# A scan kernel with experts: softmax of two chunks at once, ScalarE reading TensorE's part of z in PSUM, one more score group on ScalarE, and the last stage folded into the main block

### What is the reference?

```python
def _combine(left, right, W):
    q = left.reshape(B, T, LANES, hd)
    k = right.reshape(B, T, LANES, hd)
    v = ((left + right) @ W).reshape(B, T, LANES, hd)
    scores = jnp.einsum('btld,btmd->btlm', q, k) * hd ** (-0.5)
    att = jax.nn.softmax(scores, axis=-1)
    z = jnp.einsum('btlm,btmd->btld', att, v)
    denom = (1.0 + jnp.arange(LANES, dtype=z.dtype))[None, None, :, None]
    z = _rms_norm(z) / denom
    return left + z.reshape(B, T, C)
...
U, _, Vt = jnp.linalg.svd(W_scan_raw, full_matrices=False)
W = U @ Vt
q = x @ W_up.T
v = x @ W_v.T
q = _pscan2(q, W, identity)          # d = 1, 2, 4, ... 2048
Y = q * v @ W_proj.T
...
# experts: 2 shared, 16 routed (top 4 by softmax gate), each gelu(xn @ up.T) * gate @ down.T
x = x + scan(xn) + experts(xn)
```

### What does the change do?

- **Softmax by pairs.** The scores of chunks u+2 and u+3 share one tile, and maximum, shift, Exp, sum, reciprocal and share run once for both, in odd rounds. The products run one chunk further ahead (u+4).
- **z from PSUM.** ACT no longer copies TensorE's tile of z; it squares and scales it from `Z_BANK`, with the epsilon set in the column beside each lane. The bank is free for the next `first_lane` once these four rows are scaled (`z_pe_scaled`), and scale does them first.
- **PE's order in a round.** Now `down`, `turn` (second half of u+3), `values`, `first_lane`, `other_lanes`, in round 0 `token_values`, then `turn` (first half of u+4) and `up`; before it was `down`, `first_lane`, `turn`, `other_lanes`, `values`, `token_values`, `turn`, `up`.
- **Scores.** ACT sums 15 groups of 64 products where it summed 12, and DVE's reduction covers 33 where it covered 36.
- **Experts.** Two of them in each round with u % 4 below 3; Gelu and Exp are ordered so that the ACT table is loaded in odd rounds alone.
- **Last stage.** It is in the same block as the scan: its first loads of v and of the partial sums go out during the last rounds, and the state of the last step is not stored to DRAM.

```diff
+ACT_LANES = 1
...
-        score = [nb(f"score{j}", [P, GL, LANES]) for j in range(2)]
-        s_max = [nb(f"s_max{j}", [P, GL]) for j in range(2)]
-        s_exp = [nb(f"s_exp{j}", [P, GL, LANES]) for j in range(2)]
-        s_sum = [nb(f"s_sum{j}", [P, GL]) for j in range(2)]
...
-        z_pe = ps[Z_BANK][:, 0:C].rearrange("p (l d) -> p l d", l=LANES)
-        DVE_ROWS = (G - ACT_TILES) * LANES
-
...
+        z_pe = ps[Z_BANK].rearrange("p (l d) -> p l d", l=LANES)
+        PROD_ROWS = (G - ACT_TILES) * LANES
+        DVE_ROWS = PROD_ROWS - ACT_LANES
...
+        UP_ROUNDS = [u for u in range(UNROLL) if u % 4 != 3]
+        assert 2 * len(UP_ROUNDS) == N_EXP
...
+        def softmax_of(i, u):
+
+            return UNROLL // 2 * i + (u + 1) // 2
...
-                    wait_past(pe, z_pe_copied, UNROLL * i + u)
+                    wait_past(pe, z_pe_scaled, UNROLL * i + u)
                     for k in range(KC):
...
+                    if not last or u + 3 < UNROLL:
+                        turn(i, u + 3, 1)
+                    if not last or u + 2 < UNROLL:
+                        values(i, u + 2)
                     if not last or u + 1 < UNROLL:
                         first_lane(i, u + 1)
-                    if not last or u + 3 < UNROLL:
-                        turn(i, u + 3, 1)
-                    if not last or u + 1 < UNROLL:
                         other_lanes(i, u + 1)
-                    if not last or u + 2 < UNROLL:
-                        values(i, u + 2)
                     if u == 0:
                         token_values(i)
                     if not last or u + 4 < UNROLL:
                         turn(i, u + 4, 0)
                     for e in experts_of(u):
                         up(i, e)
+                    if u == UNROLL - 1:
+                        for e in experts_of(u - 1):
+                            down(i, e)
 
                 pe.sem_inc(both_turned, 2)
+                pe.sem_inc(y_ready, 1)
                 pe.wait_ge(w_split, 1)
+                pe.wait_ge(eps_set, 2)
                 for u in range(3):
-                    if u == 2:
...
-                        ins = nc.scalar.activation(o, o, ACT.Copy,
-                                                   accum_out=score[u % 2][:, DVE_ROWS + j // MD, 1 + j % MD:2 + j % MD])
+                        nc.scalar.activation(o, o, ACT.Copy,
+                                             accum_out=score[:, u % 2, PROD_ROWS + j // MD, 1 + j % MD:2 + j % MD])
+                    act.wait_ge(prod_ready, UNROLL * i + u + 1)
+                    for j in range(DVE_ROWS * MD, PROD_ROWS * MD):
+                        o = prod[:, j, :]
+                        ins = nc.scalar.activation(o, o, ACT.Copy, accum_out=score[:, u % 2, j // MD, 1 + j % MD:2 + j % MD])
                     ins.then_inc(score_act, 1)
...
-                    act.wait_ge(score_shifted, UNROLL * i + u + 1)
-                    nc.scalar.activation(s_exp[u % 2][:, :, :], s_exp[u % 2][:, :, :], ACT.Exp, scale=HD ** -0.5).then_inc(score_exp, 1)
+                    act.wait_ge(score_shifted, softmax_of(i, u) + 1)
+                    nc.scalar.activation(s_exp[:, :, :, :], s_exp[:, :, :, :], ACT.Exp, scale=HD ** -0.5).then_inc(score_exp, 1)
...
                 def square(i, u):
 
 
                     n = UNROLL * i + u
                     wait_past(act, sq_done, n)
-                    act.wait_ge(z_pe_ready, n + 1)
-                    act.wait_ge(left_free, n + LEFTS - 1)
-                    nc.scalar.copy(z[u % 2][:, Z_DVE:GL, 0:HD], z_pe).then_inc(z_pe_copied, 1)
                     act.wait_ge(z_ready, n + 1)
                     for j in range(GL):
                         if j == Z_DVE:
-                            act.wait_ge(z_pe_copied, n + 1)
-                        ins = nc.scalar.activation(z_sq[:, j, :], z[u % 2][:, j, :], ACT.Square,
+                            act.wait_ge(z_pe_ready, n + 1)
+                        row = z[u % 2][:, j, :] if j < Z_DVE else z_pe[:, j - Z_DVE, 0:HD + 1]
+                        ins = nc.scalar.activation(z_sq[:, j, :], row, ACT.Square,
                                                    scale=(1 + j % LANES) * HD ** -0.5, accum_out=ms[u % 2][:, j:j + 1])
                     ins.then_inc(sq_done, 1)
 
                 def scale(i, u):
                     act.wait_ge(rms_ready, UNROLL * i + u + 1)
-                    for j in range(GL):
+                    act.wait_ge(left_free, UNROLL * i + u + LEFTS - 1)
+                    for j in range(Z_DVE, GL):
+                        ins = nc.scalar.activation(z[u % 2][:, j, 0:HD], z_pe[:, j - Z_DVE, 0:HD], ACT.Copy, scale=r_rms[u % 2][:, j:j + 1])
+                    ins.then_inc(z_pe_scaled, 1)
+                    for j in range(Z_DVE):
                         ins = nc.scalar.activation(z[u % 2][:, j, 0:HD], z[u % 2][:, j, 0:HD], ACT.Copy, scale=r_rms[u % 2][:, j:j + 1])
                     ins.then_inc(z_scaled, 1)
...
                     act.wait_ge(v_formed, i + 1)
                     for h in range(2):
-                        ins = nc.scalar.copy(exp_x[:, 2 * h:2 * h + 2, :].rearrange("p g c -> p (g c)"), ps[H[h]][:, :])
+                        ins = nc.scalar.copy(hidden[1][:, h, :], ps[H[h]][:, :])
                     ins.then_inc(v_copied, 1)
...
+                    if UP_ROUNDS[e // 2] == 1:
+                        act.wait_ge(v_stored, 16 * i + 16)
...
+                    if u % 4 == 1:
                         exp(i, u + 2)
                     for e in experts_of(u - 1):
                         gelu(i, e)
-                    if not u % 2 and (not last or u + 2 < UNROLL):
+                    if u % 4 == 3 and (not last or u + 2 < UNROLL):
                         exp(i, u + 2)
                     if not last or u + 3 < UNROLL:
                         copy_turned(i, u + 3, 1)
-                    if not last or u + 3 < UNROLL:
-                        sum_scores(i, u + 3)
+                    if not last or u + 4 < UNROLL:
+                        sum_scores(i, u + 4)
+                    if last and u == UNROLL - 1:
+                        act.wait_ge(proj_turned, 1)
+                        nc.scalar.copy(proj_t, ps[QT_BANKS[0][0]][:, :].rearrange("p (k c) -> p k c", k=KC)).then_inc(proj_copied, 1)
+                        copy_product(0, 0)
...
                     products(prod, 0, G - ACT_TILES, u).then_inc(prod_ready, 1)
 
                 def sum_scores(i, u):
                     n = UNROLL * i + u
...
-                def largest(i, u):
-                    n = UNROLL * i + u
+                def largest(i, u, alone=False):
+                    n = UNROLL * i + u + (0 if alone else 1)
                     dve.wait_ge(score_raw, n + 1)
                     dve.wait_ge(score_act, n + 1)
-                    nc.vector.tensor_reduce(s_max[u % 2][:, :], score[u % 2][:, :, :], AX_X, ALU.max).then_inc(score_max, 1)
...
+                        dve.wait_ge(score_raw, 1 if start else n + 3)
+                        dve.wait_ge(score_act, 1 if start else n + 3)
...
                     dve.wait_ge(hidden_ready, N_EXP * i + e + 1)
-                    nc.vector.tensor_tensor(hidden_of(e)[:, :], ps[H[e % 2]][:, :], gate_all[r % GATES][:, :],
+                    nc.vector.tensor_tensor(hidden_of(e), ps[H[e % 2]][:, :], gate_all[r % GATES],
                                             ALU.mult).then_inc(gated_ready, 1)
 
                 def add_experts(i):
 
                     dve.wait_ge(ex_loaded, 16 * i + 16)
-                    dve.wait_ge(y_ready, i + 1)
+                    dve.wait_ge(y_ready, i + 2)
                     for h in range(2):
                         o = exp_x[:, 2 * h:2 * h + 2, :].rearrange("p g c -> p (g c)")
                         ins = nc.vector.tensor_tensor(o, o, ps[Y[h]][:, :], ALU.add)
                     ins.then_inc(part_ready, 1)
 
                 def a_round(i, u, last):
-                    mixes, shifts, scores = (not last or u + ahead < UNROLL for ahead in (1, 2, 3))
+                    mixes, scores = (not last or u + ahead < UNROLL for ahead in (1, 4))
+                    shares = u % 2 == 1 and (not last or u + 2 < UNROLL)
                     if mixes:
                         weigh(i, u + 1, last)
-                    if shifts:
-                        largest(i, u + 2)
+                    if shares:
+                        largest(i, u + 2, last and u + 3 == UNROLL)
                     if mixes:
                         add_first(i, u + 1)
                         add_pairs(i, u + 1)
-                    if shifts:
+                    if shares:
                         shift(i, u + 2)
...
-        def out_chunks(eng, a_chunk):
-
-            with eng.Fori(0, OUT_BODIES - 1) as i:
-                for u in range(OUT_UNROLL):
-                    a_chunk(i, u, False)
-            for u in range(OUT_UNROLL):
-                a_chunk(OUT_BODIES - 1, u, True)
-
```

(113 more changed lines are left out.)

318 lines of the change are left out of this document (149 added, 169 removed).

### What does the profiler show before the change?

How to read it: one execution, slowest core, us unless ns; L and a number is a source line. 1 busy time by engine, 2 the same in 40 slices (tenths; PEclk the granted TensorE clock), 3 DMA queues, 4 the chain that set the end, 5 groups by cost and what they waited for, 6 DMA issues and landing times. The chain is left out here.

```text
span 3056.4 us, 57259 instructions
## 1 busy us (share of the span) xinstructions
PE 2694.6 (88%) x11580; PEld 2055.5 (67%) x11580; DVE 2849.0 (93%) x3568; ACT 2753.7 (90%) x15241; POOL 1927.5 (63%) x813
## 2 busy tenths in 40 slices
PE   8967989889998989898989989898989899898967
PEld 7855766666676666666666766676766667676656
DVE  6769999999999999999999999999999999999932
ACT  3337999999999999999999999999999999999951
POOL 1025676676667666666766676676666666766643
PEclk9988999999999999999999999999999999999989
DMA  6662343433435343443434343443434343434326
GB/s 219 195 178 73 92 130 104 117 117 96 130 81 145 87 131 104 115 120 103 129 90 136 85 134 97 117 118 107 124 104 118 97 127 98 130 99 122 91 102 239
DMA packets 129346, 366.72 MB, mean 120 GB/s; under 512 B 19760, under 2 KB 24128, under 8 KB 129088
## 3 DMA queue, kind: packets, MB, share of 16 engines
q1 hardware_dynamic: 123968, 347.17, 40.2%
q10 hardware_dynamic: 5120, 17.30, 1.4%
HBM read 216.02 MB, written 148.37 MB: 119 GB/s over the span
## 5 line engine op out<-in xcount | busy, mean ns | idle before, releaser
L721 POOL TENSOR_TENSOR r_rms<-ms,neg_half 128x16 f32<-128x16 f32 x192 | 653.8, 3405 | 419.3 <-ACT z_sq L915 419.3
L922 ACT ACTIVATE z<-z,r_rms 128x64 f32<-128x64 f32 x3072 | 753.2, 339 | 6.0 <-POOL r_rms L721 6.0
L915 ACT ACTIVATE z_sq<-z 128x65 bf16<-128x65 f32 x3072 | 741.3, 256 | 0.0
L811 PE MATMUL ps<-w_scan,both_t 128*128 128x256 f32 x3072 | 700.2, 381 | 0.7 <-ACT both_t L887 0.7
L1043 DVE TENSOR_TENSOR prod<-ps,s_exp 128x1536 f32<-128x1536 f32 x384 | 656.8, 1751 | 13.7 <-PE ps L811 7.5
L811 PEld LDWEIGHTS ps<-w_scan,both_t 128*128 128x128 f32 x3072 | 588.9, 192 | 82.7 <-ACT both_t L887 1.1
L915 ACT ACTIVATION_READ_ACCUMULATOR z_sq<-z 128x1 f32 x3072 | 611.8, 199 | 0.0
L833 PE MATMUL ps<-exp_xt,up_t 128*128 128x512 f32 x1152 | 557.2, 627 | 22.5 <-ACT exp_x L929 21.1
L895 ACT ACTIVATE prod_act<-prod_act 128x64 f32<-128x64 f32 x2304 | 553.2, 248 | 13.1 <-DVE prod_act L976 13.1
L730 POOL TENSOR_TENSOR both<-left,X 128x1024 f32<-128x1024 f32 x192 | 453.1, 2360 | 133.1 <-issue 81.7
L846 PE MATMUL ps<-down_t,hidden 128*128 128x256 f32 x2304 | 523.4, 379 | 0.0
(11 more groups left out here) (118 smaller groups left out, 3191.4 us busy)
## 6 DMA issues: line engine op xcount, KB each, us to landing
state<-X SPq DMA_DIRECT2D x404, 256.0 KB, 3.3
left<-state SPq DMA_DIRECT2D x384, 256.0 KB, 3.8
gate_all<-gate_dram SPq DMA_DIRECT2D x256, 256.0 KB, 4.4
xnt_dram<-xn_t ACTq DMA_DIRECT2D x16, 512.0 KB, 4.7
state<-ident_rows SPq DMA_DIRECT2D x16, 512.0 KB, 5.2
exp_xt<-xnt_dram SPq DMA_DIRECT2D x16, 512.0 KB, 4.6
v_dram<-exp_x SPq DMA_DIRECT2D x16, 512.0 KB, 4.6
exp_x<-in_L_attn_x_dram SPq DMA_DIRECT2D x16, 512.0 KB, 4.9
```

The costliest lines, as they stand in the source:

```text
L721: pool.tensor_tensor(r_rms[u % 2][:, :], ms[u % 2][:, :], neg_half[:, :], ALU.pow).then_inc(rms_ready, 1)
L811: mm = pe.matmul(ps[V_BANKS[t // 2]][:, (t % 2) * C:(t % 2 + 1) * C], both_t[u % 3][:, k, t * P:(t + 1) * P], w_scan[:, k, :], start=(k == ...
L915: ins = nc.scalar.activation(z_sq[:, j, :], z[u % 2][:, j, :], ACT.Square, scale=(1 + j % LANES) * HD ** -0.5, accum_out=ms[u % 2][:, j:j ...
L922: ins = nc.scalar.activation(z[u % 2][:, j, 0:HD], z[u % 2][:, j, 0:HD], ACT.Copy, scale=r_rms[u % 2][:, j:j + 1])
```

### What were the times without the change?

| | |
|---|---|
| median of 3 runs | 3055.73 us (3055.1 to 3060.49) |
| profiled execution, its own time | 3058.17 us, span 3056.4 us |
| busy: PE, DVE, ACT, POOL | 2694.6, 2849.0, 2753.7, 1927.5 us |
| span 1000 to 1600 us: busy PE, DVE, ACT, POOL | 539.0, 595.4, 592.8, 415.7 us |
| granted TensorE clock there | 0.97 of full speed |
| span 2960 to 3056 us (last block): busy PE, DVE, ACT | 73.6, 20.6, 16.1 us |
| DMA in 2960 to 3056 us | 227 GB/s, share 0.64 |

### What was expected?

ACT alone was taken to set the scan's pace, with a new ACT-PE loop adding 5 us net a body, 80 us over 16 bodies; 3056 + 80 - 25 was given as 3110 us, range 3000 to 3155 us.

### Faster or slower?

New time over old: 1.1047, so slower.

The changed kernel takes 3376.64 us (median of 4 runs, 3375.18 to 3378.25) against 3055.51 us before: a ratio of 1.1047, 95% interval 1.1028 to 1.1066, so 321 us slower.

A forecast was written before the change was run, and what follows sets the result against it.

The forecast's parts named there:

- That the kernel gets slower: Whole kernel: 3110 us forecast against 3056 us before; slower given a chance of 0.63.
- PE's lag would be absorbed: Scan: lag absorbed and PSUM reads much under 245 ns, round 0.2 us shorter, 3000 us; faster by over 0.2% given 0.32.
- That VectorE's work falls by half a us a round, and ScalarE's hardly changes: Scan rounds: DVE saves 0.2 us by 33 groups, perhaps 0.3 us by pairs; ACT perhaps 0.1 us lower.
- the three terms given: ACT, each round: three scores add 3 x 0.245 us; z copy gives back about 0.3 us, fewer table loads 0.4 us.
- The new loop of ACT and PE: Scan: `first_lane` waits until ACT has scaled the bank, 1 us after scale begins; ACT's next copy waits for PE.
- PE's way from the scaled bank to the end of the next turn: Scan round: lanes and a turn 2.7 us, `up` 3.6, `down` 3.6, next turn 0.6, about 10.2 us before ACT copies.
- how long ACT waits in all: Scan: ACT's waits of about 2, 0.6 and, in round 0, 3 us come to 11 us a body.
- What was taken off the waits: Scan: lighter ACT work, present idle time and cheaper PSUM reads bring 11 us a body to 5 us net.
- The last stage: End of kernel: starts earlier and stores less, about 25 us off, estimated from its 96 us at 227 GB/s.

### Why the prediction had the direction right and the size wrong

**The main cause.** ScalarE (ACT) now reads TensorE's (PE's) tile of z out of PSUM twice, with the power -0.5 on GpSimd between, so the bank is held until ACT has scaled its rows. PE's next `first_lane` waits for that in every round (400 us of the 2400 us between 400 and 2800 us, 16 us before). What PE does behind it (first and other lanes, a turn, `up`, `down`, the next turn) is what ACT waits for before it can sum scores and scale again. With the old copy put back alone, and all the rest of the change in place, the kernel took 3086.7 us instead of 3376.6 us: 290 of the 321 us.

**That the kernel gets slower.** The forecast was 3110 us, at most 3155; it took 3376.6 us. The prediction gave the slower side 0.63, for the right reason, the new loop; that PE's lag would be absorbed, its way to 3000 us, did not happen.

**That VectorE's work falls by half a us a round, and ScalarE's hardly changes.** Right. Between 1000 and 1600 us VectorE is busy for 13.5 us a round instead of 14.0 us, and ScalarE for 13.7 us instead of 13.9 us; 0.1 us less was forecast for ScalarE, although the three terms given (0.74 us more, 0.3 and 0.4 us less) cancel. The table loads fell as foretold: 76 in 150 rounds, 6.1 a body. Reads out of PSUM helped a little: scale begins its twelve SBUF rows 0.78 us after its four PSUM rows, 195 ns for each, where the twelve SBUF rows follow each other at 240 ns (2.99 us less the 0.35 us of the last one, over 11; the forecast's 245 ns had the last one's full duration in it). The Trainium skill, "Perfetto Trace Analysis", section "Optimizing Scalar/DVE Operations", puts the overhead of a Scalar operation at about 93 ns on SBUF and 51 ns on PSUM; the trace agrees with that difference of 42 ns, at 45 ns.

**The new loop of ACT and PE.** Right in kind, and right in size for the waits that it was worked out for. The prediction put PE's way from the scaled bank to the end of the next turn at 10.2 us (its terms as printed add up to 10.5 us, but each step starts before the stated end of the last); from 1512.55 us it is 10.2 us in the trace. It said waits of 2 us in rounds 2, 6 and 10, and 0.6 us behind them; the trace has 2.1 to 2.3 us and 0.48 us.

**The step that failed: how long ACT waits in all, since PE's slow clock was left out.** The prediction put ACT's waits at 11 us a body of 12 rounds (16 bodies make the scan); they were 26.6 us. Its sum took PE's first and other lanes, the two steps that sum the tile of z, at full speed. But PE now stands 2.5 to 4.5 us before `first_lane` in the rounds with u % 4 of 0 and 1, and behind such a wait its clock is down: first and other lanes take 3.4 to 4.4 us in the mean instead of 2.3 us, 10.2 us a body more in all, just where the first half's turn, which ACT also waits for, stands behind them. So ACT waits for that turn too, in rounds 1, 4, 5, 8 and 9, for 1.7 to 2.2 us in the mean and 9.2 us a body; the sum has none of these waits. In round 0 `token_values` holds ACT up for 5.9 us where 3 us were forecast; where the lanes ran at full speed in round 0, in the kernel with three score groups given back, it was 3.2 us. When PE computed part of the values twice in its wait, so that it stood still for less, the clock was 0.99 instead of 0.93, the five waits were gone, and the kernel took 3216.5 us: 160 us less, or 10 us a body, with more work. The waits that were forecast in rounds 2, 6 and 10 and behind them measured 7.9 us a body; with the 9.2 us, the 5.9 us and 3.3 us of small waits at the copy of the turned tile and at the sums they make up the 26.6 us but for 0.3.

**What was taken off the waits.** The prediction took 6 us a body off for lighter work, cheaper reads from PSUM and idle time that was there before. Measured over the whole scan, 26.6 us of waits became 21.6 us of time (1.80 x 12), so 5 us. Right.

**The last stage.** 25 us less was forecast, 33 us measured (from the last scaling to the end 77.9 us against 111.1 us). Nearly right, and the start took 7 us more.

**What the other parts do.** Reading z from PSUM and the new order of PE, put into the kernel before alone, cost 75 us. Most of the difference to 290 us is read from two runs. With the three score groups given back to VectorE the kernel took 3164.7 us, 212 us less: the sums lie on the loop with 0.72 us a round (138 us in 192 rounds), and the slow lanes that went with them make up, by estimate, 78 us. With `down` moved behind the values, into PE's wait, it took 3202.6 us, 174 us less, of which slow lanes are by estimate 64 us. These gains overlap and must not be added.

**What is left without the held bank.** With the copy put back the scan is still 54 us longer than before, which belongs to the other parts. ACT and VectorE are both busy for 98% there. ACT has three more sums as well as the copy. VectorE's sum of pairs takes 1607 ns instead of 1171 ns, 0.44 us a round or 84 us in 192 rounds, which eats up nearly all that VectorE was to save. Which of the two engines sets the pace there no run separates.

**What was not tried.** A second buffer for TensorE's tile of z would keep the reads from PSUM and open the loop. All eight banks are in use, and no kernel with one was run.

### What carries over to other kernels?

- To drop a copy out of PSUM is to hold the bank longer. Follow the bank from its last reader to the next writer, and on to what that engine does next, before the saved copy is counted: here a saving of about 0.2 us a round on ACT brought 2.0 us of waits. The Trainium skill, "Perfetto Trace Analysis", section "Matmuls", advises that matmul groups rotate through PSUM banks so that the evacuation of one overlaps the next; this trace bears it out in the reverse, with one bank and a wait of 2.7 us a round (400.2 us in 150 rounds).
- In a loop between two in-order engines, order counts as well as work: one move of `down` into a wait was worth 174 us, and three small sums inside the loop cost 212 us, of which their own time is 138 us.
- A wait on PE is to be priced with the slower matmuls that may stand behind it: here 10.2 us a body of twelve rounds, nearly as much as all the waits that were forecast.

### What did the runs show of the hardware?

PE's clock falls within a single round. Windows of the changed kernel (length, busy us of PE, PEld, DVE, ACT, POOL, then the granted clock, DMA share and GB/s), over the wait of 4.48 us, the first and other lanes behind it, and what follows; then the wait of 2.46 us and what is behind it:

```profile
1490.50:1495.00 4.50, 0.04 (x1) 0.00 (x0) 4.46 (x6) 4.50 (x36) 3.12 (x2) 0.76 0.26 85
1495.00:1497.00 2.00, 1.98 (x5) 1.62 (x6) 1.93 (x3) 2.00 (x9) 0.90 (x1) 0.50 0.00 0
1497.00:1500.00 3.00, 3.00 (x11) 2.35 (x10) 0.43 (x2) 0.84 (x4) 2.89 (x2) 0.55 0.00 0
1500.00:1507.00 7.00, 7.00 (x28) 4.63 (x26) 6.84 (x7) 5.22 (x35) 2.65 (x2) 1.00 0.57 169
...
1538.00:1540.40 2.40, 0.01 (x1) 0.00 (x0) 2.37 (x2) 2.40 (x19) 2.31 (x2) 1.00 0.84 207
1540.50:1544.40 3.90, 3.90 (x10) 3.11 (x11) 2.03 (x2) 2.79 (x12) 3.34 (x3) 0.56 0.00 0
1544.40:1550.00 5.60, 5.60 (x23) 3.48 (x22) 5.38 (x8) 4.92 (x35) 1.85 (x2) 1.00 0.35 90
```

PE stood idle in the first and the fifth of these stretches. Behind both the granted clock is 0.50 to 0.56 of full speed, the lower of its two levels of 1.2 and 2.4 GHz for nearly all of the time, and then it is 1.00 again; in the first the clock was down for part of the wait itself (0.76). The Trainium skill, "TensorE: Matmul & The Clock Gate", section "What's actually happening", has the same two levels, half rate from idle and full rate once busy; the trace agrees on the levels, at 0.50 and 1.00.

The length of the wait alone does not tell which it will be. In the changed kernel the lanes behind the waits of 1.6 us were at full speed in every round, and those behind the waits of 2.46 us in round 8 were slow in every body, at 3.95 us instead of 2.27 us, so 1.7 us more. But with 12 score groups on ScalarE the lanes were at full speed behind waits of up to 2.81 us, and with `down` moved behind one of 3.85 us; with the values computed in part twice they were slow behind one of 1.96 us.

One DVE operation on the same 768 elements, the sum of pairs, took 1607 ns in the mean with the copy put back and 1171 ns before. Which neighbour stretches it was not tested.

```profile
L1250 DVE TENSOR_TENSOR prod<-prod 128x768 f32<-128x768 f32 x167 | 268.4, 1607 | 0.0
...
L1065 DVE TENSOR_TENSOR prod<-prod 128x768 f32<-128x768 f32 x170 | 199.1, 1171 | 0.0
```
